# A new table of times, which sets the order of every engine's work in a software-pipelined attention stack

## The edit

The table is set anew for the four engines and for the transfers; PERIOD stays 18.48. The steps and their waits stay as they are. Taken over one period, with n the newest job in it, the orders that differ most are:

- GpSimd before: add0(n), add1(n), scale0(n), tables, add2(n), add3(n), scale1(n), scale2(n), sum0(n-1), tail(n), rstd(n-2), sum1(n-1), scale3(n). After: add0(n), sum1(n-2), tail(n-1), tables, scale0(n), add1(n), add2(n), scale1(n), scale2(n), sum0(n-1), add3(n), rstd(n-2), scale3(n). "tables" runs once in four jobs, in both for the layer that comes next.
- Transfers before: shift(n), down(n-1), wo(n). After: wo(n-2), shift(n), down(n-5). "wo" and "down" load weights, after the last tile of layers 0 to 3 only.
- TensorE: "mean" moves from behind the next job's second projection to before a job's sixth, "var" stands between the first and the second projection, and pv0 and turnp1 change places; score0 and pv1 go ahead of the fifth projection.
- VectorE: "wo" goes ahead of the fourth product, "var" ahead of the first product, and the first "sum" ahead of the second "score".

```diff
--- before.py
+++ after.py
@@ -31,34 +31,33 @@
 PERIOD = 18.48
 TIMES = {
     "sync": [
-        ("shift", 0, 62.26), ("wo", 0, 73.42), ("down", 0, 91.06),
+        ("shift", 0, 88.29), ("wo", 0, 119.99), ("down", 0, 185.15),
     ],
     "pool": [
-        ("tables", 0, -93.22), ("add", 0, -58.08), ("add", 1, -57.67), ("scale", 0, -57.45), ("add", 2, -54.48),
-        ("add", 3, -51.27), ("scale", 1, -49.44), ("scale", 2, -49.21), ("tail", 0, -48.57),
-        ("scale", 3, -40.36), ("sum", 0, -30.16), ("sum", 1, -24.67), ("rstd", 0, -9.34),
+        ("tables", 0, -56.92), ("add", 0, -42.13), ("scale", 0, -36.60), ("add", 1, -35.07), ("add", 2, -35.03),
+        ("scale", 1, -32.40), ("scale", 2, -32.11), ("add", 3, -30.89), ("scale", 3, -23.82),
+        ("tail", 0, -21.44), ("sum", 0, -13.25), ("sum", 1, -4.77), ("rstd", 0, 7.01),
     ],
     "act": [
-        ("proj", 0, 18.95), ("proj", 1, 20.01), ("proj", 2, 22.73), ("proj", 3, 24.07), ("proj", 4, 32.71),
-        ("turn", 0, 35.76), ("proj", 5, 36.29), ("turn", 1, 39.29), ("turn", 2, 41.82), ("turn", 3, 47.90),
-        ("score", 0, 53.95), ("score", 1, 56.23), ("turnp", 0, 60.24), ("turnp", 1, 64.53), ("pv", 0, 65.37),
-        ("pv", 1, 68.19), ("mean", 0, 74.77), ("up", 0, 85.29),
+        ("proj", 0, 20.41), ("proj", 1, 25.80), ("proj", 2, 30.37), ("proj", 3, 31.11), ("proj", 4, 35.35),
+        ("turn", 0, 35.74), ("proj", 5, 37.93), ("turn", 1, 44.92), ("turn", 2, 49.06), ("turn", 3, 52.31),
+        ("score", 0, 53.92), ("score", 1, 61.49), ("turnp", 0, 67.21), ("pv", 0, 69.58), ("turnp", 1, 70.96),
+        ("pv", 1, 72.22), ("mean", 0, 74.58), ("up", 0, 90.33),
     ],
     "dve": [
-        ("proj", 0, -46.26), ("proj", 1, -44.71), ("squares", 0, -41.83), ("proj", 2, -40.88),
-        ("squares", 1, -39.30), ("norms", 0, -39.01), ("norms", 1, -38.44), ("norms", 2, -37.68),
-        ("norms", 3, -36.97), ("norms", 4, -36.70), ("norms", 5, -34.99), ("norms", 6, -34.83),
-        ("norms", 7, -34.51), ("norms", 8, -34.40), ("norms", 9, -34.16), ("norms", 10, -32.66),
-        ("norms", 11, -32.46), ("proj", 3, -29.67), ("score", 0, -11.42), ("score", 1, -9.80),
-        ("sum", 0, -9.77), ("sum", 1, -8.78), ("wo", 0, 7.89), ("var", 0, 10.54), ("wide", 0, 14.26),
-        ("up", 0, 24.29), ("down", 0, 26.96),
+        ("proj", 0, -18.51), ("proj", 1, -17.90), ("squares", 0, -16.63), ("proj", 2, -15.16),
+        ("squares", 1, -15.05), ("norms", 0, -11.90), ("norms", 1, -11.02), ("norms", 2, -10.60),
+        ("norms", 3, -9.65), ("norms", 4, -9.58), ("norms", 5, -9.10), ("norms", 6, -8.70), ("norms", 7, -8.38),
+        ("norms", 8, -8.33), ("norms", 9, -7.74), ("norms", 10, -6.51), ("norms", 11, -5.89),
+        ("proj", 3, -4.09), ("score", 0, 13.68), ("sum", 0, 17.32), ("score", 1, 17.39), ("sum", 1, 19.81),
+        ("wo", 0, 32.62), ("var", 0, 35.95), ("wide", 0, 39.51), ("up", 0, 49.89), ("down", 0, 51.69),
     ],
     "pe": [
-        ("proj", 0, -87.91), ("proj", 1, -86.91), ("proj", 2, -79.87), ("proj", 3, -77.39), ("proj", 4, -72.94),
-        ("turn", 0, -70.19), ("proj", 5, -69.63), ("turn", 1, -64.06), ("turn", 2, -59.42), ("turn", 3, -56.44),
-        ("score", 0, -53.79), ("score", 1, -51.27), ("turnp", 0, -42.85), ("turnp", 1, -38.36),
-        ("pv", 0, -38.21), ("pv", 1, -35.82), ("wo", 0, -34.18), ("mean", 0, -29.58), ("var", 0, -26.15),
-        ("wide", 0, -22.23), ("up", 0, -17.93), ("down", 0, -15.48),
+        ("proj", 0, -111.68), ("proj", 1, -111.47), ("proj", 2, -107.53), ("proj", 3, -106.29),
+        ("proj", 4, -97.96), ("turn", 0, -97.16), ("proj", 5, -93.38), ("turn", 1, -91.29), ("turn", 2, -88.41),
+        ("turn", 3, -86.50), ("score", 0, -82.85), ("score", 1, -78.24), ("turnp", 0, -72.20),
+        ("pv", 0, -68.09), ("turnp", 1, -66.86), ("pv", 1, -63.55), ("wo", 0, -60.49), ("mean", 0, -57.63),
+        ("var", 0, -56.14), ("wide", 0, -51.95), ("up", 0, -46.50), ("down", 0, -41.81),
     ],
 }
```

## The program it belongs to

```python
def attn_layer(x, Wqkv, qs, ksc, Wo):
    q, k, v = split_heads(x @ Wqkv)                    # 16 heads of 64
    q = l2norm(q) * qs ; k = l2norm(k) * ksc
    q = q * cos * scale + rotate_half(q) * sin * scale
    k = k * cos / scale + rotate_half(k) * sin / scale
    out = local_attention(q, k, v)                     # windows of 32, each sees itself and the one before
    return out @ Wo
def ffn_layer(x, g, bln, W1, b1, W2, b2):
    xn = (x - mu) / jnp.sqrt(var + 1e-05) * g + bln
    a, gate = jnp.split(xn @ W1 + b1, 2, -1)
    return a * gelu(gate) @ W2 + b2
for i in range(6):
    x = attn_layer(shift_tokens(x), ...) + x
    x = ffn_layer(shift_tokens(x), ...) + x
return x0 + s * silu(x)                                # s: the 16-head causal attention
```

## Where the time went without the edit

| what | value |
|---|---|
| time, median of 3 | 600.84 us (600.78 to 601.37) |
| profiled execution | 600.67 us, span of its slowest core 598.9 us |
| spans of the cores | 589.6 to 598.9 us |
| busy TensorE (matmul) | 538.8 us, 90% |
| busy VectorE | 486.9 us, 81% |
| busy ScalarE | 409.0 us, 68% |
| busy GpSimd | 357.3 us, 60% |
| from 463 to 537 us: TensorE, VectorE busy | 73.29 and 68.37 of 74 us |
| from 537 to 599 us: TensorE, VectorE busy | 47.04 and 33.88 of 62 us |
| "tables" on GpSimd | 6 times, 2365 ns at the median |

### Its profile

How to read it: one execution, slowest core, us unless ns; L and a number is a source line. 1 busy time by engine, 2 the same in 40 slices (tenths; PEclk the granted TensorE clock), 3 DMA queues, 4 the chain that set the end, 5 groups by cost and what they waited for, 6 DMA issues and landing times.

```text
span 598.9 us, 15659 instructions; the slowest of 8 cores (589.6 to 598.9 us)
## 1 busy us (share of the span) xinstructions
PE 538.8 (90%) x5644; PEld 384.2 (64%) x5644; DVE 486.9 (81%) x1088; ACT 409.0 (68%) x815; POOL 357.3 (60%) x364
## 2 busy tenths in 40 slices
PE   0789999688999989999899999999999999999864
PEld 0456655235677657776577766776777767777753
DVE  7477878557899997999979999799998999999533
ACT  1575544246668867788767887588777887778742
POOL 7156656267856676656766667556757567566410
PEclk9899999978999999999999999899999999999978
DMA  8200000401100053010521105021041311101100
GB/s 232 90 2 2 1 2 1 150 26 37 37 14 25 2 177 96 16 36 2 176 73 37 38 2 177 25 87 36 2 174 28 85 37 30 37 7 31 37 2 19
DMA packets 7292, 31.23 MB, mean 52 GB/s; under 512 B 1136, under 2 KB 2544, under 8 KB 6448
## 3 DMA queue, kind: packets, MB, share of 16 engines
q1 hardware_dynamic: 7216, 30.22, 16.8%
HBM read 18.16 MB, written 0.26 MB: 31 GB/s over the span
## 4 chain that ended last, share of the span: by engine, by line
POOL 37%; issue 28%; DVE 19%; PE 14%; ACT 2%; DMA 0%; POOLq 0%; DVEq 0%; ACTq 0%
POOL rots L309 16%; POOL rots L301 10%; POOL p L321 6%; DVE n L542 4%; DVE rots L534 4%; PE sc L665 3%; PE fb L665 3%; POOL rstd L294 2%; DVE rtmp L560 2%; DVE rtmp L563 2%; DVE rn L565 2%; POOL ltable L270 2%; PE pj L723 1%; POOL kT L316 1%; PE tq L673 1%
## 5 line engine op out<-in xcount | busy, mean ns | idle before, releaser
L309 POOL TENSOR_TENSOR rots<-rots,rn 128x512 f32<-128x512 f32 x96 | 99.0, 1043 | 97.1 <-DVE rn L565 97.1
L723 PE MATMUL pj<-wattn,x 128*128 128x512 f32 x288 | 152.5, 632 | 3.9 <-DVE rots L534 3.7
L301 POOL TENSOR_TENSOR rots<-rots 128x512 f32<-128x512 f32 x96 | 121.3, 1275 | 24.3 <-DVE rots L534 24.3
L534 DVE TENSOR_TENSOR rots<-pj,ltable 128x1024 f32<-128x1024 f32 x96 | 116.9, 1219 | 21.2 <-ACT sq L394 19.7
L723 PEld LDWEIGHTS pj<-wattn,x 128*128 128x128 f32 x288 | 46.4, 194 | 40.8 <-issue 37.0
L278 POOL TENSOR_TENSOR p<-p,rinv 128x128 f32<-128x128 f32 (+3 forms) x64 | 46.1, 722 | 42.6 <-DVE rinv L509 41.8
L408 ACT COPY qT<-tq 64x512 f32<-64x512 f32 x96 | 55.6, 580 | 19.5 <-PE tq L731 19.0
L770 PEld LDWEIGHTS ob<-pT,vbuf 128*64 128x64 f32 x1536 | 49.6, 139 | 28.9 <-issue 24.2
L394 ACT ACTIVATE sq<-pj 128x512 f32<-128x512 f32 x96 | 57.9, 603 | 12.6 <-PE pj L723 11.8
L731 PE MATMUL tq<-ident,rots 128*128 128x128 f32 x384 | 59.9, 279 | 6.6 <-POOL rots L309 6.3
L321 POOL TENSOR_TENSOR p<-p,rinv 128x512 f32<-128x512 f32 x48 | 50.1, 1043 | 24.3 <-DVE rinv L590 24.3
(11 more groups left out here) (120 smaller groups left out, 984.4 us busy)
## 6 DMA issues: line engine op xcount, KB each, us to landing
wattn<-in_wattn SPq DMA_DIRECT2D x6, 2176.0 KB, 10.9
vbuf<-vbuf SPq DMA_DIRECT2D x24, 384.0 KB, 4.2
wffn<-in_wffn SPq DMA_DIRECT2D x6, 537.5 KB, 4.6
vbuf<-vbuf SPq DMA_DIRECT2D x18, 128.0 KB, 4.0
table<-in_table SPq DMA_DIRECT2D x1, 512.0 KB, 12.9
xtok<-in_x SPq DMA_DIRECT2D x1, 256.0 KB, 2.8
sq<-in_wo SPq DMA_DIRECT2D x1, 256.0 KB, 4.5
out<-rots SPq DMA_DIRECT2D x2, 128.0 KB, 1.9
```

The source lines that it names most:

```text
L301: nc.gpsimd.tensor_tensor(own, own, other, ALU.add).then_inc(added, 1)
L309: nc.gpsimd.tensor_tensor(r3, r3, rn[:, n % 2, at:at + H // 2].unsqueeze(2).broadcast_to([128, H // 2, DH]), ALU.mult).then_inc(normed, 1)
L534: nc.vector.tensor_tensor(rots[:, qk::2, part].rearrange("p k (h d) -> p k h d", d=DH), src.unsqueeze(1).broadcast_to([128, 2, H // 2, DH] ...
L723: mm(pj[:, i % 2, :], x[:, 128 * t:128 * t + 128], wattn[:, l % 2, 512 * i:512 * i + 512], start=True, stop=True).then_inc(proj_ready, 1)
```

## Measured

The edit saved 3.3% of the run time.

The kernel with the new table takes 580.74 us (median of 4 runs, 580.54 to 581.0), beside 600.81 us for the kernel before in the same rounds: ratio 0.967, 95% interval 0.9652 to 0.9687. In the profiled execution the spans of the cores lie between 577.1 and 579.1 us. Some executions are slower, with a lower granted clock on some cores, and the times in this document leave these out.

What follows compares the result with a forecast made beforehand. The prediction took TensorE to bound the steady stretch, with the chain of waits through GpSimd: 600.8 - 11 (most of five layer starts) - 2 (TensorE's waits) = 588 us, 8 times in 10 between 580 and 598.

Steps and rivals of the forecast that it cites:

- TensorE has only about 1% idle in an ordinary period: On TensorE, in ordinary periods: little waiting left to remove, so 2 us counted for moving "mean" and shorter waits before turns.
- The tables make the period at a layer start 2.31 us too long: On GpSimd, between first scale and adds: 20.75 instead of 18.44 us at five layer starts, 11.6 us, counted as 11.
- the late shift: In the transfers: next layer's first shift stood behind "wo" and weights; TensorE waited 7.5 us in four places, not added.
- The 2.33 us of the tables fit in where GpSimd waits for the norms: On GpSimd, ahead of a first scale: waits of 97.1 us over 24 jobs, 4.0 us each, have room for them.
- The 6.3 us of waits before the turns shrink with the tables: On TensorE, before the turns: moving GpSimd's tables shortens these waits; part of the 2 us counted.
- "Mean" two projections ahead of "var" takes most of the 7.5 us wait for the centred values: On TensorE: "mean" two projections ahead instead of one turn removes most of that wait; part of the 2 us counted.
- The way to the other side: On GpSimd: reordered steps waiting for VectorE delay each last turn; half a microsecond per job eats 11 us; slower 0.10.

## Looking back

### Why the prediction had the right sign and too small a gain

The forecast was 588 us in a range of 580 to 598 us; the kernel took 580.74 us, a gain of 20 us where 13 us was expected. The sum was made of the wrong terms, and that the time still fell inside the range, at its edge, is in part luck: the largest term was near its size for another reason, one was far too small, and a loss had no term.

**The main cause.** About 13 of the 20 us come from the ordinary period of a job, which fell from 18.43 to 17.78 us in 20 of the 23 periods. TensorE runs through that period with one wait of 0.18 us before and one after, so the 0.65 us lie in how long its unchanged work takes, and that depends on its order: with the old table, new transfers and an early "mean", moving two TensorE steps so that 64-column work stands together and the output projection follows a projection shortened the period from 18.65 to 18.40 us, 4.7 us in all. For the rest of the 0.65 us the same is read from the starts of the groups in the two timelines, and not shown by a run of its own. The orders of the engines that feed it must fit, or waits come in. With one TensorE step of the new table put back (the transpose of the first probabilities, from ahead of the third projection to behind it) the kernel took 588.78 us, and its period was 18.22 us: longer by just the 0.44 us by which the wait ahead of that projection grew. With GpSimd's rows put back it took 586.09 us with a period of 18.15 us, and TensorE waited 0.23 and 0.26 us per job for a sum and a scale. How much VectorE's and ScalarE's rows give by themselves stays open.

**TensorE has only about 1% idle in an ordinary period, so the moves of its steps were counted as 2 us.** This step failed most: it sized a term of about 13 us at 2 us. A busy share of 99% was taken for a floor, but busy time itself fell by 15.8 us for the same 5644 matmuls: the same groups took longer or shorter by what stood before and behind them.

**The tables make the period at a layer start 2.31 us too long, at five starts, 11.6 us.** The excess was real, the cause wrong. A 2.33 us operation stood in the chain of waits beside an excess of 2.31 us, and the two were taken for one. It was the shift of values, which the queue held until it had issued 2.2 MB of weights, 0.4 us ahead; TensorE stood 2.23 us for it. With the transfers' rows alone changed the kernel took 592.76 us and every period until the jobs ran out was 18.43 us, with the tables where they had been; with the tables moved as well it took 595.83 us. There were four such starts, not five, and the transfers gave 9.4 us. The forecast saw the late shift and rightly refused to add the two, but credited the wrong one.

**The 2.33 us of the tables fit in where GpSimd waits for the norms.** They fit GpSimd, which still waits 126.5 us for norms. But the new place is beside VectorE's xn, which took 2.54 us there instead of 0.35 us and made four periods 1.27 us longer. With xn read from PSUM and the table otherwise that of after, the kernel took 575.55 us: the new place costs 5.2 us, and the forecast had no term for it.

**The 6.3 us of waits before the turns shrink with the tables.** They did not: 5.8 us remain. Before as after these are two waits in the first two jobs, at 121 and 137 us before and at 124 and 139 us after; before, the first tables among the jobs began at 153.59 us, behind both.

**"Mean" two projections ahead of "var" takes most of the 7.5 us wait for the centred values.** The wait fell to 1.2 us, but it was not worth its size. Moved alone beside the new transfers, "mean" made the kernel slower, 597.09 us against 592.76 us: about 3.1 us pass in the traces from the start of the first projection to that of the third, through ScalarE's square and VectorE's product, and the old wait was a part of these. The step pays only with other work put in its place.

**The way to the other side,** half a microsecond lost in each job as a scale stands behind a sum, an add and rstd, did not come: TensorE waited for a scale in the first two jobs only, GpSimd's wait ahead of rstd fell from 34.6 to 9.7 us, and with its old order put back the kernel was slower (586.09 us).

So 9.4 us from the transfers, 13 us from the ordinary period and 1.3 us from the last three periods, less 5.1 us at layer starts, make 18.6 us of the 20.1 us measured; 1.5 us are not assigned.

### What to carry to other kernels

In a software pipeline read the period on one engine, step to like step, and split it into ordinary and long ones before pricing anything; an operation of the right length in a long period is no proof that it made it long. A busy share of 99% does not say that another order has nothing to give. A wait that a row names may stand inside a longer one, so ask what the engine would wait for next, and expect steps of several engines to pay only together. A queue of transfers that waits in order should not hold a small urgent transfer behind a large one that is needed much later.

### What the runs showed of the hardware

- xn, a VectorE operation with fp32 from SBUF to SBUF, took 0.345 us alone, 1.33 us when it started beside a GpSimd add, and 2.54 us beside the 2.36 us tables; read from PSUM it took 0.41 us in all jobs. The 2.54 us began at 309.29 us, while a GpSimd copy ran and 0.09 us ahead of the tables, and yet lasted until the tables had ended. The product with an input from PSUM kept its 1.21 us beside a GpSimd add. The Trainium skill, "SBUF — State Buffer", section "SBUF: two separate sides", says that a VectorE operation in a two-port mode and a GpSimd operation exclude each other for a whole instruction, and "VectorE: DVE Perf Modes", section "Why PSUM operands drop a tier", that an operand in PSUM keeps VectorE out of that mode; these runs agree with both. The hold itself cost nothing in the old table (603.76 us without it, ratio 1.0018) and 5.2 us in the new one.
- A group of matmuls has a price that depends on its neighbours. With the old table, new transfers and an early "mean", the stretch from "up" to "down" took 6.64 us in the order projection, values, scores, output projection, and 6.38 us in the order scores, values, projection, output projection; in it the 16 matmuls of the output projection took 1.89 us behind scores and 1.79 us behind a projection. What in TensorE makes the difference no run here shows.
- In the trace of the kernel before, TensorE's granted clock was 1.00 (2.4 GHz) until 376 us, 0.50 (1.2 GHz) from 377 to 379 us and 1.00 again from 380 us, after TensorE had stood 1.92 us up to 375.00 us. The 12 matmuls of "up" took 2.56 us there from their start to that of the next group, and 1.31 us in an ordinary period. Behind waits of 2.46, 2.23 and 0.89 us in the same places of other layers no such fall shows.
